# Exchanging the slots of X and initial in a streaming row-scale kernel, with the bias addition on GpSimd alone

**Profile.** One profiled execution on the slowest core, in us unless ns is written; L12 is line 12 of the kernel. 1 busy time (PEld: TensorE's weight loads), 2 busy tenths in 40 slices (PEclk: granted clock), 3 DMA queues, 4 the chain that ended last, 5 costly groups with the idle time before them and its releaser, 6 DMA issues.

```text
span 936.7 us, 964 instructions
## 1 busy us (share of the span) xinstructions
PE 14.0 (1%) x16; PEld 5.1 (1%) x16; DVE 792.9 (85%) x449; ACT 3.6 (0%) x5; POOL 287.1 (31%) x68
## 2 busy tenths in 40 slices
PE   5000000000000000000000000000000000000000
PEld 2000000000000000000000000000000000000000
DVE  2989899998897888978889798896988979889793
ACT  1000000000000000000000000000000000000000
POOL 1323333331233312333123332133321333213330
DMA  9999999999999999999999999999999999999998
GB/s 404 448 402 440 438 420 420 435 444 439 425 427 430 448 425 439 423 434 442 434 420 432 435 437 439 442 413 437 449 420 437 442 416 441 445 425 430 427 439 355
DMA packets 9539, 402.68 MB, mean 430 GB/s; under 512 B 1073, under 2 KB 1089, under 8 KB 1089
## 3 DMA queue, kind: packets, MB, share of 16 engines
q1 hardware_dynamic: 9504, 402.66, 99.6%
q10 hardware_dynamic: 34, 0.02, 0.0%
HBM read 268.45 MB, written 134.22 MB: 430 GB/s over the span
## 4 chain that ended last, share of the span: by engine, by line
DVE 46%; DMA 46%; issue 4%; PE 1%; DVEq 1%; SPq 0%; ACT 0%
DMA x_halves<-in_r_X_dram 46%; DVE products L173 18%; DVE init_tiles L191 15%; DVE x_halves L178 13%; PE alphas_all L145 1%; PE products L149 1%; DVE scales L173 1%; DVEq L41 0%; DMA init_tiles<-in_L_rec_alphas_dram 0%; DVEq L160 0%; SPq L94 0%; ACT bias_all L217 0%; DVEq L183 0%; SPq L104 0%; DVEq L185 0%
## 5 line engine op out<-in xcount | busy, mean ns | idle before, releaser
L204 POOL TENSOR_TENSOR x_halves<-x_halves,bias_all 128x2048 f32<-128x2048 f32 x64 | 286.9, 4503 | 621.6 <-DVE scales L173 621.6
L173 DVE CUSTOM_DVE_ANT_0 products<-x_halves,alphas_all 128x2048 f32<-128x2048 f32 x128 | 293.8, 2296 | 82.8 <-DMA x_halves<-in_r_X_dram 63.1
L191 DVE SCALAR_TENSOR_TENSOR init_tiles<-init_tiles,scales,x_halves 128x2048 f32<-128x2048 f32 x128 | 292.4, 2346 | 46.1 <-DMA init_tiles<-in_r_initial_dram 43.8
L178 DVE TENSOR_TENSOR x_halves<-x_halves,bias_all 128x2048 f32<-128x2048 f32 x64 | 203.9, 3225 | 0.0
L173 DVE DVE_READ_ACCUMULATOR2_ANT scales<- 128x1 f32 x128 | 17.9, 140 | 0.0
L145 PE MATMUL alphas_all<-init_tiles,ones 1*128 1x512 f32 x8 | 7.2, 1072 | 2.4 <-DMA init_tiles<-in_L_rec_alphas_dram 2.4
L149 PE MATMUL products<-init_tiles,ones 1*128 1x512 f32 x8 | 7.0, 1056 | 0.0
L149 PEld LDWEIGHTS products<-init_tiles,ones 1*128 1x128 f32 x8 | 2.7, 332 | 4.2 <-issue 3.6
L145 PEld LDWEIGHTS alphas_all<-init_tiles,ones 1*128 1x128 f32 x8 | 2.5, 325 | 5.5 <-issue 5.5
L217 ACT COPY bias_all<-products 128x512 f32<-128x512 f32 x4 | 2.3, 585 | 11.5 <-PE products L149 11.5
L217 ACT ACT_TABLE_LOAD x1 | 1.3, 1283 | 1.9 <-issue 1.9
## 6 DMA issues: line engine op xcount, KB each, us to landing
x_halves<-in_r_X_dram SPq DMA_DIRECT2D x32, 4096.0 KB, 29.5
out_dram<-init_tiles SPq DMA_DIRECT2D x1, 4096.0 KB, 29.4
out_dram<-init_tiles SPq DMA_DIRECT2D x2, 2048.0 KB, 13.5
init_tiles<-in_r_initial_dram SPq DMA_DIRECT2D x16, 29.0
out_dram<-init_tiles SPq DMA_DIRECT2D x15, 51.7
init_tiles<-in_L_rec_alphas_dram ACTq DMA_DIRECT2D x1, 8.0 KB
init_tiles<-in_L_rec_bias_dram ACTq DMA_DIRECT2D x1, 8.0 KB, 7.0
```

Of the source, the lines that this page charges most:

```text
L173: nc.vector.tensor_tensor_reduce(out=products[:], in0=x_halves[:, h, r], in1=alphas_all[:], scale=1.0, scalar=0.0, op0=ALU.mult, op1=ALU.a ...
L178: nc.vector.tensor_tensor(x_halves[:, h, r], x_halves[:, h, r], bias_all[:], ALU.add).then_inc(shifted[h][r], 1)
L191: nc.vector.scalar_tensor_tensor(out=row, in0=row, scalar=scales[:, h, r:r + 1], in1=x_halves[:, h, r], op0=ALU.mult, op1=ALU.add).then_in ...
L204: nc.gpsimd.tensor_tensor(x_halves[:, h, r], x_halves[:, h, r], bias_all[:], ALU.add).then_inc(shifted[h][r], 1)
```

**Old kernel.**

- median of 3 runs: 938.08 us
- the profiled execution, its own time: 938.53 us
- its span: 936.7 us
- DMA queue of SyncE, share of 16 engines: 99.6%
- VectorE busy: 792.9 us (85%)
- GpSimd busy: 287.1 us (31%)
- TensorE, ScalarE busy: 14.0 us, 3.6 us (1%, 0%)
- VectorE idle, waiting for X: 63.1 us
- VectorE idle, waiting for initial: 43.8 us

**Reference program.**

```python
B, D = (16384, 2048)                 # all float32
scale = X @ alphas                   # one number for each row
return initial * scale + X + bias    # alphas (D, 1), bias (D,)
```

**Modification.** X now has two slots of a whole tile, in which bias is added and the result is built and from which it is stored; initial has two buffers of half a tile. GpSimd adds bias to all eight rows of a tile. VectorE first takes the dot products of all eight rows, and then the mixes, each after the addition of its row. In the queue the order for tile n is: X of n once tile n-2 has been stored, the store of n-1 once it is mixed, and the two halves of initial of n. For the last tile the halves of initial come ahead of the store of the tile before, each after the mixes of the same half of that tile. X of the first tile comes in two halves, and the last tile is stored in two.

```diff
-        x_halves = sbuf("x_halves", [PARTITIONS, HALVES, HALF_ROWS, D])
-        init_tiles = sbuf("init_tiles", [PARTITIONS, SLOTS, ROWS, D])
+        x_tiles = sbuf("x_tiles", [PARTITIONS, SLOTS, ROWS, D])
+        init_halves = sbuf("init_halves", [PARTITIONS, HALVES, HALF_ROWS, D])
         bias_all = sbuf("bias_all", [PARTITIONS, D])
-        scales = sbuf("scales", [PARTITIONS, HALVES, HALF_ROWS])
+        scales = sbuf("scales", [PARTITIONS, SLOTS, HALVES, HALF_ROWS])
...
-        staging = init_tiles[0:1, SLOTS - 1].rearrange("p r d -> p (r d)")
+        staging = x_tiles[0:1, SLOTS - 1].rearrange("p r d -> p (r d)")
...
-        x_loaded = [sem(f"x_loaded{h}") for h in range(HALVES)]
-        init_loaded = [sem(f"init_loaded{s}") for s in range(SLOTS)]
+        x_loaded = [sem(f"x_loaded{s}") for s in range(SLOTS)]
+
+        second_loaded = sem("second_loaded")
+        init_loaded = [sem(f"init_loaded{h}") for h in range(HALVES)]
...
-            def load_x(n, h):
-                sp.dma_start(x_halves[:, h], tile_of(X, n)[:, half(h)]).then_inc(x_loaded[h], DMA_DONE)
-
-            def load_init(n, s):
-                sp.dma_start(init_tiles[:, s], tile_of(initial, n)).then_inc(init_loaded[s], DMA_DONE)
+            def load_init(n, h):
+                sp.dma_start(init_halves[:, h], tile_of(initial, n)[:, half(h)]).then_inc(init_loaded[h], DMA_DONE)
+
+            def load_x(n, s):
+                sp.dma_start(x_tiles[:, s], tile_of(X, n)).then_inc(x_loaded[s], DMA_DONE)
 
             def wait_mixes(n, h):
 
                 sp.wait_ge(mixes_done, n * ROWS + (h + 1) * HALF_ROWS)
 
             def store(n, s):
-                sp.dma_start(tile_of(out, n), init_tiles[:, s]).then_inc(stored[s], DMA_DONE)
-
-            load_x(0, 0)
+                sp.dma_start(tile_of(out, n), x_tiles[:, s]).then_inc(stored[s], DMA_DONE)
+
+            sp.dma_start(x_tiles[:, 0, half(0)], tile_of(X, 0)[:, half(0)]).then_inc(x_loaded[0], DMA_DONE)
+            sp.dma_start(x_tiles[:, 0, half(1)], tile_of(X, 0)[:, half(1)]).then_inc(second_loaded, DMA_DONE)
             load_init(0, 0)
-            load_x(0, 1)
+            load_init(0, 1)
 
             sp.wait_ge(bias_spread, BANKS)
-            load_init(1, 1)
+            load_x(1, 1)
             wait_mixes(0, 0)
-            load_x(1, 0)
-
-
+            load_init(1, 0)
             wait_mixes(0, 1)
             store(0, 0)
-            load_x(1, 1)
-
-            with sp.Fori(1, PASSES) as k:
+            load_init(1, 1)
+
+            def tile(k, s):
+                n = k * SLOTS + s
+
+                sp.wait_ge(stored[s], k * DMA_DONE)
+                load_x(n, s)
+
+                wait_mixes(k * SLOTS + (s - 1), 1)
+                store(k * SLOTS + (s - 1), (s - 1) % SLOTS)
+                load_init(n, 0)
+                load_init(n, 1)
+
+            with sp.Fori(1, PASSES - 1) as k:
                 for s in range(SLOTS):
-                    n = k * SLOTS + s
-                    wait_mixes(k * SLOTS + (s - 1), 0)
-                    load_x(n, 0)
-
-                    sp.wait_ge(stored[s], k * DMA_DONE)
-                    load_init(n, s)
-                    wait_mixes(k * SLOTS + (s - 1), 1)
-                    load_x(n, 1)
-                    store(k * SLOTS + (s - 1), (s - 1) % SLOTS)
-
-            for first, after in LAST_PIECES:
-                sp.wait_ge(mixes_done, LAST * ROWS + after)
-                sp.dma_start(tile_of(out, LAST)[:, first:after],
-                             init_tiles[:, LAST % SLOTS, first:after]).then_inc(last_stored, DMA_DONE)
+                    tile(k, s)
+            tile(PASSES - 1, 0)
+
+            last_slot = LAST % SLOTS
+            sp.wait_ge(stored[last_slot], (PASSES - 1) * DMA_DONE)
+            load_x(LAST, last_slot)
+            for h in range(HALVES):
+
+                wait_mixes(LAST - 1, h)
+                load_init(LAST, h)
+            store(LAST - 1, (LAST - 1) % SLOTS)
+            for h in range(HALVES):
+                wait_mixes(LAST, h)
+                sp.dma_start(tile_of(out, LAST)[:, half(h)],
+                             x_tiles[:, last_slot, half(h)]).then_inc(last_stored, DMA_DONE)
             for s in range(SLOTS):
                 sp.wait_ge(stored[s], len(range(s, LAST, SLOTS)) * DMA_DONE)
-            sp.wait_ge(last_stored, len(LAST_PIECES) * DMA_DONE)
...
-                    loads = k * (SLOTS * DMA_DONE) + (s + 1) * DMA_DONE
+                    dve.wait_ge(x_loaded[s], k * DMA_DONE + DMA_DONE)
                     for h in range(HALVES):
-
-                        dve.wait_ge(x_loaded[h], loads)
-                        for i, r in enumerate(ROW_ORDER):
-                            if i:
-
-
-                                dve.wait_ge(dotted[h][ROW_ORDER[i - 1]], tiles)
+                        if h == 1 and s == 0:
+                            dve.wait_ge(second_loaded, DMA_DONE)
+                        for r in range(HALF_ROWS):
+
+
+                            if r:
+                                dve.wait_ge(dotted[h][r - 1], tiles)
+                            elif h:
+                                dve.wait_ge(dotted[h - 1][HALF_ROWS - 1], tiles)
                             nc.vector.tensor_tensor_reduce(
-                                out=products[:], in0=x_halves[:, h, r], in1=alphas_all[:], scale=1.0,
-                                scalar=0.0, op0=ALU.mult, op1=ALU.add,
-                                accum_out=scales[:, h, r:r + 1]).then_inc(dotted[h][r], 1)
-                        for r in range(DVE_SHIFTS):
-                            nc.vector.tensor_tensor(x_halves[:, h, r], x_halves[:, h, r], bias_all[:],
-                                                    ALU.add).then_inc(shifted[h][r], 1)
-
-
-                        dve.wait_ge(dotted[h][ROW_ORDER[-1]], tiles)
-                        dve.wait_ge(shifted[h][DVE_SHIFTS - 1], tiles)
-                        if h == 0:
-                            dve.wait_ge(init_loaded[s], k * DMA_DONE + DMA_DONE)
+                                out=products[:], in0=x_tiles[:, s, h * HALF_ROWS + r], in1=alphas_all[:],
+                                scale=1.0, scalar=0.0, op0=ALU.mult, op1=ALU.add,
+                                accum_out=scales[:, s, h, r:r + 1]).then_inc(dotted[h][r], 1)
+
+
+                    dve.wait_ge(dotted[HALVES - 1][HALF_ROWS - 1], tiles)
+                    for h in range(HALVES):
+                        dve.wait_ge(init_loaded[h], k * (SLOTS * DMA_DONE) + (s + 1) * DMA_DONE)
                         for r in range(HALF_ROWS):
-                            if r == DVE_SHIFTS:
-
-                                dve.wait_ge(shifted[h][HALF_ROWS - 1], tiles)
-                            row = init_tiles[:, s, h * HALF_ROWS + r]
+
+                            dve.wait_ge(shifted[h][r], tiles)
+                            row = x_tiles[:, s, h * HALF_ROWS + r]
                             nc.vector.scalar_tensor_tensor(
-                                out=row, in0=row, scalar=scales[:, h, r:r + 1], in1=x_halves[:, h, r],
+                                out=row, in0=init_halves[:, h, r], scalar=scales[:, s, h, r:r + 1], in1=row,
                                 op0=ALU.mult, op1=ALU.add).then_inc(mixes_done, 1)
 
         @block.gpsimd
         def _(pool):
             pool.wait_ge(bias_ready, BANKS)
-            with pool.Fori(0, TILES) as n:
-                tiles = n + 1
-                for h in range(HALVES):
-                    for r in ROW_ORDER[:POOL_SHIFTS]:
-
-                        pool.wait_ge(dotted[h][r], tiles)
-                        nc.gpsimd.tensor_tensor(x_halves[:, h, r], x_halves[:, h, r], bias_all[:],
-                                                ALU.add).then_inc(shifted[h][r], 1)
+            with pool.Fori(0, PASSES) as k:
+                for s in range(SLOTS):
+                    for h in range(HALVES):
+                        for r in range(HALF_ROWS):
+
+                            pool.wait_ge(dotted[h][r], k * SLOTS + (s + 1))
+                            row = x_tiles[:, s, h * HALF_ROWS + r]
+                            nc.gpsimd.tensor_tensor(row, row, bias_all[:], ALU.add).then_inc(shifted[h][r], 1)
```

More of the change, by code:

```diff
@@ L10 @@
 HALVES = 2
-DVE_SHIFTS = 2
 SLOTS = 2
@@ L33, in rec_scale_program @@
     LAST = TILES - 1
-    POOL_SHIFTS = HALF_ROWS - DVE_SHIFTS
-    ROW_ORDER = list(range(DVE_SHIFTS, HALF_ROWS)) + list(range(DVE_SHIFTS))
-    LAST_PIECES = [(0, HALF_ROWS), (HALF_ROWS, HALF_ROWS + 2), (HALF_ROWS + 2, ROWS)]
     assert B % TILE_ROWS == 0 and D % BANK == 0 and D % SPRAY == 0 and TILES % SLOTS == 0
@@ L136, in _ @@
             for s in range(SLOTS):
                 sp.wait_ge(stored[s], len(range(s, LAST, SLOTS)) * DMA_DONE)
-            sp.wait_ge(last_stored, len(LAST_PIECES) * DMA_DONE)
+            sp.wait_ge(last_stored, HALVES * DMA_DONE)
         @block.tensor
```

**Forecast.** The prediction took transfers to bound the kernel (936 us of the 936.7 us span). With the same bytes, no gap in the queue and nothing gained at the end, the changes summed to zero: 937.9 us, range 934 to 941.5.

**Effect.** Run time went up by 2.5%.

The changed kernel takes 962.05 us (median of 5 runs, 960.27 to 963.71) against 938.29 us for the kernel before on the same chip (5 runs, 937.91 to 938.78). The ratio is 1.0254, with a 95% interval of 1.0240 to 1.0268: it is slower by 2.5%, 24 us.

The account below looks back on a forecast made before the run.

Parts of the forecast that it names:

- The transfers bound the kernel, and the change moves the same bytes: Whole kernel: 402.66 MB at 430 GB/s alone take 936 us of the 936.7 us span; the change moves the same bytes.
- The new slots and the new order of the queue cost nothing by themselves: Transfer queue: 64 KB and 32 KB runs only change owners, and the new order leaves no gap; zero cost.
- Additions of 8 x 4.50 = 36 us a tile and VectorE work of about 38 us a tile, side by side: Each tile: GpSimd 36 us and VectorE about 38 us, against 58.5 us of transfers; neither engine becomes the limit.
- The last four mixes of a tile end 9.4 us after initial has landed, and the next store is issued 29 us after the landing of the store before it, 10 us before the queue is empty: Queue between stores: initial lands at 19.5 us, four mixes take 9.4, the store is issued at about 29; no gap.
- That GpSimd would be done at about 19 us: Tile n-1: GpSimd's additions, begun about 17 us before the store of n-2 landed, end about 19 us after it.
- The slack of 10 us: Queue between stores: the next store is issued at about 29 us, 10 us before the queue would be empty.
- At the end the last mixes are over earlier, under the same 39 us of stores: Tail: the last mixes, over at 922.6 us before, end still earlier under the same 39 us of stores; nothing gained.
- The way to slower that the prediction named: GpSimd additions beside mixes stretch from 4.5 to about 7 us; 14 stores 2-3 us late; about 970 us; slower overall 0.20.

**Why the prediction was wrong.**

**The main cause.** GpSimd's bias additions and VectorE's mixes (initial times scale plus X) take turns in SBUF. When both are at work, one addition and one mix take 6.5 us together, nearly the 4.50 + 2.35 us of one after the other. With all eight additions of a tile on GpSimd they last beyond the eight dot products and fall on the mixes. In the first two tiles and in the last, the eight mixes take 36 us instead of 18, and the last of them ends 55 us after the first dot product began; with the additions left out it was 37 us in the first and the last tile (8 x 2.39 for the dots, 18.2 for the mixes). In the middle, where the mixes wait for initial in any case, only about two of the eight meet additions, and the eight take about 26 us. Three runs show the cause. With nearly the same load on GpSimd, but on a scratch row that no mix waits for, the kernel took 962.3 us, as the changed kernel did (962.05). With the additions left out it took 938.3 us. With half of them on VectorE, and slots and order of the queue as changed, it took 939.3 us. That the place where the engines meet is the access to SBUF is read from the dot products, which have one input and the output in PSUM and kept their 2.30 us; which of the two matters wasn't tried.

**The transfers bound the kernel, and the change moves the same bytes.** Right, and it is why late stores in all 16 tiles cost only 24 us: against the run without additions the first two stores and the last mix of the last tile came 18 us late. In the middle each store came about 8 us later after the landing of the one before, and the queue had work left for nearly all of that.

**The new slots and the new order of the queue cost nothing by themselves.** Right: with the additions left out, the ratio to the kernel before was 1.0003 (0.9994 to 1.0013).

**Additions of 8 x 4.50 = 36 us a tile and VectorE work of about 38 us a tile, side by side.** Here the prediction failed. Each was set against 58.5 us of transfers, and the mixes were counted at 2.35 us even while GpSimd was adding. That price came from a kernel in which GpSimd's additions ran mostly beside dot products, and never beside a mix. Beside mixes, additions took up to 6.6 us (4.95 on average over all 128) and mixes up to 6.7 us (3.58 on average). The row that warned was on the page of before: VectorE's own addition at 3225 ns, where the mix, with as many elements and as many inputs from SBUF, took 2346. Two instances of it, 4.17 us beside GpSimd and 2.28 us alone, show VectorE waiting out an addition of GpSimd.

**The last four mixes of a tile end 9.4 us after initial has landed, and the next store is issued 29 us after the landing of the store before it, 10 us before the queue is empty.** Wrong by the same mistake. That GpSimd would be done at about 19 us was nearly right: in a tile of the middle it ended 20.4 us after that landing (385.35 to 405.74 us). But the sum had the first four mixes done by the time initial had landed, at 19.5 us. The first two took 6.5 us each, beside GpSimd's last additions, and ended only at 22.5 us. Six were left, and the store was issued 36 us after the landing (at 421.49 us). It landed a median 22.0 us after issue, of which the 8.39 MB at 430 GB/s are 19.5: the queue held about 2.5 us of work. Without the additions the store was issued after 28.5 us, and landed 29.6 us later. The slack of 10 us existed, and the turns used most of it.

**At the end the last mixes are over earlier, under the same 39 us of stores.** Wrong. They were over at 946.9 us instead of 922.6, after the queue had run dry: from 925 to 950 us the DMA engines were busy for 66%. Putting initial ahead of the last but one store gained nothing here, as no mix of the last tile waited for initial.

**Where the 22 us of the spans went**, against the run with the additions left out, by the issue of X, which marks the landing of a store (tiles counted from 0): 10.7 us by the load of tile 4 (209.65 against 198.94 us), at the stores of the first tiles, where the pipeline has no lead yet; 2.7 us more by that of tile 15 (852.55 against 839.10), 0.25 us a tile; and 8.8 us in the tail (the spans end at 958.5 and 936.3 us). That the middle's 0.25 us a tile come from single DMA engines running dry ahead of others, with 2.5 us of lead, is argued only.

**The way to slower that the prediction named**, additions of GpSimd stretched by the mixes beside them, is half of what happened. It left the mixes at 2.35 us, and they were stretched more, from 2.35 to 6.5 us against 4.5 to 6.5. It saw each of 14 tiles late by 2 to 3 us (970 us); in fact the middle nearly held pace and the loss lay at both ends. It was put forward as something that might happen, while about half of VectorE's 64 additions in the kernel before had already shown it.

**What to carry to other kernels.**

When two rows of a page do work of the same size and one is slower, look at its single instances and what the other engines did beside them: a mean between two values can be a wait hidden in busy time. Before work moves from VectorE to GpSimd, ask beside which VectorE instructions it will run. Here it was free beside dot products with an operand and the result in PSUM, and beside mixes with two operands in SBUF a pair gained 0.35 us of 6.85. In a kernel bound by transfers, count the delay of a tile where the queue has little ahead, at the first stores and the last, and not only in the steady middle.

**What the runs showed of the hardware.**

- An fp32 addition of GpSimd (128x2048, two inputs) and a mix of VectorE with two SBUF inputs took 6.5 us as a pair when they met, against 4.50 and 2.35 us apart. The trace shows the wait on neither engine as idle time.
- The one that came second waited for the one already running: an addition of VectorE that met the last 2.03 us of one of GpSimd took 4.17 us instead of 2.28, while that of GpSimd kept its 4.50 us.
- A dot product with one input in SBUF, and the other and its output in PSUM, took 2.30 us with or without additions beside it, and the additions beside it 4.50 us.
- The same addition with one row as both of its inputs took 3.6 us alone instead of 4.5, and weighed less on the mixes beside it: 2.93 us on average, where additions with two different inputs, on a scratch row, gave 3.57. The kernel then took 941.5 us instead of 962.3.
